# A four-sequence decoder layer: unread bf16 products at ten of TensorE's waits

## The diff under test

At ten places TensorE computes `n` products of a 128x128 part and a 128x512 tile of zeros, both bf16, into the bank that the next step is about to fill, and nobody reads them. For that the wait for the empty bank is moved ahead of the wait for the operand. The tile `warmb` is set by VectorE's first instruction, and TensorE waits for it once; the waits for the constants and the first weights move into the first projection. The first row tile's transposes move ahead of the wait for the tables.

```diff
+WARM = {(0, "proj", 0): 11, (0, "kt", 0): 36, (0, "kt", 1): 13, (1, "at", 0): 6, (1, "wo", 0): 8, (2, "kt", 0): 14, (2, "kt", 1): 14,
+        (2, "t2", 0): 12, (3, "t2", 0): 12, "rows": 42}
...
+        warmb = sb("warmb", [P, 512], BF16)
...
+            def warm(name, n=None):
+
+                for _ in range(WARM.get(name, 0) if n is None else n):
+                    mm(one(banks.of(name)), warmb[:, 0:P], warmb[:], start=True, stop=True)
+
             def project1(b):
                 F = fr(b)
+                banks.wait_empty(pe, (b, "proj", 0))
+                warm((b, "proj", 0))
+                if b == 0:
+                    pe.wait_ge(consts_made, 1)
+                    pe.wait_ge(ld_w1, 32)
                 pe.wait_ge(ld_xT[b], 16)
...
             def turn_k(b, t):
+                banks.wait_empty(pe, (b, "kt", t))
+                warm((b, "kt", t))
                 pe.wait_ge(packed_k, b * TT + t + 1)
...
-            def turn4(name, src):
+            def turn4(name, src, ready, count):
                 banks.wait_empty(pe, name)
+                warm(name)
+                pe.wait_ge(ready, count)
...
-            def rows(b, name, rhs):
+            def rows(b, name, rhs, *turned):
                 banks.wait_empty(pe, name)
+                warm(name)
+                for earlier in turned:
+                    banks.wait_emptied(pe, earlier)
...
-            pe.wait_ge(consts_made, 1)
-            pe.wait_ge(ld_w1, 32)
+            pe.wait_ge(warmb_made, 1)
...
             def turn_rows(i):
-                pe.wait_ge(ld_xg[i % 4], 16 * (i // 4 + 1))
                 if i:
                     pe.wait_ge(xe_ready, i)
+                else:
+                    for _ in range(WARM["rows"]):
+                        mm(psA[:, 1, :], warmb[:, 0:P], warmb[:], start=True, stop=True)
+                pe.wait_ge(ld_xg[i % 4], 16 * (i // 4 + 1))
...
+            turn_rows(0)
             pe.wait_ge(tables_made, 1)
-            turn_rows(0)
             turn_rows(1)
...
+            v.memset(warmb[:], 0.0).then_inc(warmb_made, 1)
```

More of the change, by code:

```diff
@@ L539, in decoder_kernel @@
         consts_made = sem("consts_made")
+        warmb_made = sem("warmb_made")
         pads_made = sem("pads_made")
@@ L704, in fill @@
                 ins.then_inc(banks.filled[banks.of(name)], 1)
+            def warm(name, n=None):
+                for _ in range(WARM.get(name, 0) if n is None else n):
+                    mm(one(banks.of(name)), warmb[:, 0:P], warmb[:], start=True, stop=True)
             def project1(b):
                 F = fr(b)
+                banks.wait_empty(pe, (b, "proj", 0))
[3 more added lines that the diff above has]
+                    pe.wait_ge(ld_w1, 32)
                 pe.wait_ge(ld_xT[b], 16)
                 for t in range(TT):
-                    banks.wait_empty(pe, (b, "proj", t))
+                    if t:
+                        banks.wait_empty(pe, (b, "proj", t))
                     o = two(banks.of((b, "proj", t)))
@@ L735, in turn16 @@
             def turn16(name, src):
-                banks.wait_empty(pe, name)
                 o = two_bf16(banks.of(name))
@@ L746, in turn_q @@
             def turn_q(b, t):
+                banks.wait_empty(pe, (b, "qt", t, 0))
+                warm((b, "qt", t, 0))
                 pe.wait_ge(packed_q, b * TT + t + 1)
                 for s in range(2):
+                    if s:
+                        banks.wait_empty(pe, (b, "qt", t, s))
                     turn16((b, "qt", t, s), lambda j: fr(b).qpack[:, t, 32 * s + 2 * j:32 * s + 2 * j + 2, :].rearrange("p a c -> p (a c)"))
@@ L753, in max_scores @@
                 F, name = fr(b), (b, "max", n)
+                banks.wait_empty(pe, name)
+                warm(name)
                 if n == 0:
@@ L784, in scoresT @@
                 F = fr(b)
+                banks.wait_empty(pe, (b, "exp", g, 0))
+                warm((b, "exp", g, 0))
                 if g % (G1 // 2) == 0:
@@ L874, in front @@
                 elif step == "at":
-                    pe.wait_ge(attn1, b + 1)
-                    turn4((b, "at", 0), fr(b).att1)
+                    turn4((b, "at", 0), fr(b).att1, attn1, b + 1)
                 elif step == "wo":
@@ L879, in front @@
                         pe.wait_ge(ld_w1o, 16)
-                    banks.wait_emptied(pe, (b, "at", 0))
-                    rows(b, (b, "wo", 0), wo1)
+                    rows(b, (b, "wo", 0), wo1, (b, "at", 0))
                 elif step == "a2t":
-                    pe.wait_ge(att2_ready, b + 1)
-                    turn4((b, "a2t", 0), fr(b).att2)
+                    turn4((b, "a2t", 0), fr(b).att2, att2_ready, b + 1)
                 elif step == "x1t":
-                    pe.wait_ge(x1_ready, b + 1)
-                    turn4((b, "x1t", 0), fr(b).x1)
+                    turn4((b, "x1t", 0), fr(b).x1, x1_ready, b + 1)
                 elif step == "xm":
-                    banks.wait_emptied(pe, (b, "a2t", 0))
-                    banks.wait_emptied(pe, (b, "x1t", 0))
-                    rows(b, (b, "xm", 0), fr(b).q2T)
+                    rows(b, (b, "xm", 0), fr(b).q2T, (b, "a2t", 0), (b, "x1t", 0))
             def values3_project(b, t):
@@ L918, in scores3 @@
                 QK3 = bk(b).QK3
+                banks.wait_empty(pe, (b, "s3", 2 * c))
+                warm((b, "s3", 2 * c))
                 pe.wait_ge(summed3[b], 3 + c)
@@ L922, in scores3 @@
                 for a in range(2):
-                    banks.wait_empty(pe, names[a])
+                    if a:
+                        banks.wait_empty(pe, names[a])
                     q, k = QK3[:, G3 + 2 * c + a, :], QK3[:, (2 * c + a) // REP3, :]
@@ L932, in turn_p @@
             def turn_p(b, c):
+                banks.wait_empty(pe, (b, "pt3", 2 * c))
+                warm((b, "pt3", 2 * c))
                 pe.wait_ge(norm3[b], c + 1)
@@ L957, in out3 @@
                 t, half = n // 2, n % 2
+                if half == 0:
+                    banks.wait_empty(pe, (b, "wo3", t))
+                    warm((b, "wo3", t))
                 if n == 0:
@@ L963, in out3 @@
                 name = (b, "wo3", t)
-                if half == 0:
-                    banks.wait_empty(pe, name)
                 for h in range(half * H3 // 2, (half + 1) * H3 // 2):
@@ L974, in logits @@
                     pe.wait_ge(ld_gate, 16)
+                banks.wait_empty(pe, (b, "lg", 0))
+                warm((b, "lg", 0))
                 banks.wait_emptied(pe, (b, "t2", 0))
@@ L999, in back @@
                 if step == "t1":
-                    pe.wait_ge(xn_ready[0], b + 1)
-                    turn4((b, "t1", 0), bk(b).xnb)
+                    turn4((b, "t1", 0), bk(b).xnb, xn_ready[0], b + 1)
                 elif step == "v3":
@@ L1014, in back @@
                 elif step == "t2":
-                    pe.wait_ge(xn_ready[1], b + 1)
-                    turn4((b, "t2", 0), bk(b).xn2)
+                    turn4((b, "t2", 0), bk(b).xn2, xn_ready[1], b + 1)
                 elif step == "lg":
```

## The program it belongs to

```python
x = _layernorm(x + _L0_attn_ref(x, wq, wk, wv, wo, lambda_q1, lambda_k1, lambda_q2, lambda_k2))  # 32 heads of 8, two softmaxes
x = _layernorm(x + _L0_xattn_ref(x, ctx_1024, Wq, bq, Wk, bk))  # softmax(q k^T), x_m = x @ attention^T
x = _layernorm(x + _L0_ffn_ref(x, norm1_w, norm2_w, wq, wk, wv, wo, gate_w, w1, w3, w2))

def _L0_ffn_ref(...):
    h = hidden_states + attention(rmsnorm(hidden_states, norm1_w), wq, wk, wv, wo)  # 16 heads of 128, causal
    return h + moe(rmsnorm(h, norm2_w), gate_w, w1, w3, w2)                         # top 2 of 8 experts, F = 512
```

## Where the time went without the edit

| what | value |
| --- | --- |
| time, median of 3 (lowest to highest) | 904.83 us (904.09 to 904.92) |
| the profiled execution's own time | 902.3 us |
| its span in the trace | 900.6 us |
| TensorE busy | 744.1 us, 83% |
| VectorE, ScalarE, GpSimd busy | 444.4, 323.6, 279.1 us |
| mean granted clock | 0.915 |
| chain of waits, TensorE's share | 59% (VectorE 20%, ScalarE 10%, issue 5%, GpSimd 4%) |
| clock in 12 to 16, 16 to 20, 20 to 32 us | 1.00, 0.68, 0.50 (TensorE's work stops at 13.2 us) |
| clock in 32 to 36, 36 to 48 us | 0.69, 1.00 |
| clock in 208 to 212, 212 to 216, 228 to 232 us | 0.57, 0.50, 0.50 |
| clock in 692 to 696, 696 to 700, 700 to 704 us | 0.66, 0.50, 0.56 |
| clock in 716 to 720, 720 to 724, 724 to 744, 748 to 752 us | 1.00, 0.57, 0.50, 1.00 |
| waits before the transposes of xn2, blocks 2 and 3 | 3.5 and 3.5 us |
| eight products of L714 at full clock, at 39.71 us | 2.37 us |
| transposes of block 3 at 721.19 us, logits at 723.27 us | 1.13 us, 1.89 us |

### Its profile

How to read it: one execution, slowest core, us unless ns; L and a number is a source line. 1 busy time by engine, 2 the same in 40 slices (tenths; PEclk the granted TensorE clock), 3 DMA queues, 4 the chain that set the end, 5 groups by cost and what they waited for, 6 DMA issues and landing times.

```text
span 900.6 us, 12231 instructions
## 1 busy us (share of the span) xinstructions
PE 744.1 (83%) x4479; PEld 479.1 (53%) x4479; DVE 444.4 (49%) x1063; ACT 323.6 (36%) x680; POOL 279.1 (31%) x290
## 2 busy tenths in 40 slices
PE   3778788985868999977989996788888829999995
PEld 1524333344634556844545574577677615666664
DVE  4588765546675434777734424365542243322212
ACT  1256434524313664312466411346541002222221
POOL 5130000017232233305733204556631232333221
PEclk8779999997887999979999997899998858999999
DMA  9940003200000000000000006000030711111104
GB/s 229 204 78 3 9 3 142 79 17 24 7 3 1 3 2 1 12 1 19 8 3 1 1 1 210 0 25 1 1 129 12 234 48 36 48 48 48 36 24 151
DMA packets 31258, 42.82 MB, mean 48 GB/s; under 512 B 3744, under 2 KB 22944, under 8 KB 30944
## 3 DMA queue, kind: packets, MB, share of 16 engines
q1 hardware_dynamic: 28080, 33.51, 13.5%
q0 software_dynamic: 2976, 8.17, 2.9%
q10 hardware_dynamic: 144, 0.36, 0.1%
HBM read 27.00 MB, written 14.63 MB: 46 GB/s over the span
## 4 chain that ended last, share of the span: by engine, by line
PE 59%; DVE 20%; ACT 10%; issue 5%; POOL 4%; DMA 2%; SPq 0%; DVEq 0%; ACTq 0%; POOLq 0%
PE psS L1047 9%; DVE negmX L1162 5%; PE psK L967 5%; PE psK L1065 4%; PE psK L913 3%; PE psA L820 3%; ACT P3Y L1637 2%; PE psS L769 2%; PE psS L714 2%; PE psK L950 2%; PE psS L766 2%; PE psS L967 2%; PE psS L739 2%; PE psA L847 1%; DVE QK3Y L1337 1%
## 5 line engine op out<-in xcount | busy, mean ns | idle before, releaser
L1047 PE MATMUL psS<-ew,xeT 128*128 x184 | 85.6, 609 | 0.6 <-issue 0.6
L1162 DVE TENSOR_REDUCE negmX<-psS 128x4 f32<-128x1024 f32 (+1 forms) x62 | 73.8, 1218 | 9.7 <-PE psS L769 9.0
L1562 ACT ACTIVATE PTX<-psS 128x1024 f32<-128x1024 f32 x66 | 66.0, 1045 | 22.9 <-PE psS L795 22.4
L1760 POOL TENSOR_TENSOR rbY<-rbY,rope3s 128x512 f32<-128x512 f32 x30 | 38.2, 1274 | 100.7 <-ACT rbY L1625 100.7
L1484 DVE TENSOR_TENSOR hid<-sil,psS 128x512 f32<-128x512 f32 x23 | 15.8, 688 | 93.7 <-PE psS L1047 93.7
L1768 POOL TENSOR_TENSOR rc3Y<-sm3Y,neg 128x4 f32<-128x4 f32 x24 | 24.3, 1012 | 121.7 <-ACT P3Y L1637 121.7
L1637 ACT ACTIVATE P3Y<-psK,mx3Y 128x128 f32<-128x128 f32 x84 | 34.2, 420 | 63.2 <-DVE mx3Y L1332 63.2
L1047 PEld LDWEIGHTS psS<-ew,xeT 128*128 128x128 f32 x184 | 35.8, 196 | 36.7 <-issue 35.6
L913 PE MATMUL psK<-nTY,wq 128*128 128x256 f32 x160 | 46.9, 446 | 3.6 <-ACT P3Y L1637 3.6
L1748 POOL TENSOR_TENSOR rstd<-var,neghalf 128x2 f32<-128x2 f32 x8 | 5.6, 704 | 139.8 <-DVE var L1230 139.6
L1315 DVE TENSOR_TENSOR raY<-psK,rope3s 128x512 f32<-128x512 f32 x26 | 17.9, 690 | 53.2 <-ACT rbY L1625 53.0
(11 more groups left out here) (465 smaller groups left out, 1683.4 us busy)
## 6 DMA issues: line engine op xcount, KB each, us to landing
ew<-in_e SPq DMA_DIRECT2D x24, 512.0 KB, 7.0
xs_dram<-zrow SPq DMA_DIRECT2D x1, 8256.0 KB, 47.5
wq<-in_w3q SPq DMA_DIRECT2D x1, 2048.0 KB, 10.3
wo<-in_w3o SPq DMA_DIRECT2D x1, 2048.0 KB, 8.3
yg<-y_dram SPq DMA_DIRECT2D x8, 256.0 KB, 4.4
out<-acc SPq DMA_DIRECT2D x8, 128.0 KB, 1.7
xTsX<-in_xT SPq DMA_DIRECT2D x3, 256.0 KB, 4.0
xsX<-in_x SPq DMA_DIRECT2D x3, 256.0 KB, 3.2
```

Source lines behind the costliest of these rows:

```text
L1047: last = mm(psS[:, i % 2, lo // 2:lo // 2 + F], xeT[:, i % 2, k * P:(k + 1) * P], w[:, lo + k * F:lo + (k + 1) * F], start=(k == 0), stop= ...
L1162: empty(v.tensor_reduce(fr(b).negm[:, half, t, :, s, j:j + pairs], two(banks.of(name)).rearrange("p (a j k) -> p a j k", a=2, j=pairs), AX ...
L1562: empty(a_.activation(F.PT[:, (3 * g + c) % PTN, :], two(banks.of(name)), ACT.Exp, scale=HD1 ** -0.5), name)
L1760: p_.tensor_tensor(S.rb[:, i], S.rb[:, i], rope3s[:, 1, :].unsqueeze(1).broadcast_to([P, 2, T]), ALU.mult)\
```

## A guess before measuring

TensorE's waits and the half-clock work behind them were taken to bound the chain; the terms made 13.4 us, of which 12.3 was taken since VectorE and GpSimd bound parts: 892.5 us, between 887.5 and 898.5.

## Measured

Faster: a run takes 0.98% less time than it did.

On the first chip the changed kernel took 895.46 us (median of 4, 895.37 to 897.21) against 904.88 us (904.09 to 905.15) for the kernel before: ratio 0.9902, 95% interval 0.9885 to 0.9919. The ratios and their intervals are those of the measurement and not quotients of the medians. The change makes the kernel faster in both. How much depends on the kernel before: its executions on the other chips lie between 896.9 and 905.6 us (one slow execution of 1017.8 us, at a granted clock of 0.724, is left out), and on the first chip all four lay above 904 us.

What follows compares the result with a forecast made beforehand.

Steps and rivals of the forecast that it cites:

- The start: First eight products, 5.00 us against 2.37 at full clock: 2.4 us less if eleven unread products fit before the input.
- The first keys: First key and query transposes, at clock 0.50 until about 34.5 us: 2.5 us less.
- The handover from 200 to 232 us: GpSimd's additions carry most of the chain; only key transposes and the eight products behind them gain: 2.0 us.
- Sequence 2's norm and what follows: Third block's norm, its logits and what follows to 703 us: 2.0 us less.
- Last transposes and logits: Last block's transposes and logits: 1.2 us less.
- The expert stage: First eight expert products, 6.51 us against 3.44 for the next eight, plus the row transposes: 3.3 us less.
- the three terms: Third block's norm to 703 us, last block's transposes and logits, and expert products with row transposes: 2.0 + 1.2 + 3.3 us.
- The other side: Clock does not rise for the unread products; the 42 and 36 overrun their waits: about 915 us; slower 0.04.

Runs made afterwards that it cites:

- products in the middle alone: Unread products only at the four places between sequences 1 and 2 (6, 8, 14, 14), against the kernel before: 901.13 us, ratio 1.0017.

## Afterwards

### Why the prediction was right in its direction and missed in several of its terms

The main cause of the gain is that wide unread products keep TensorE's array busy in its waits, so that the work behind several of them runs at 2.4 instead of 1.2 GHz. Shown: with no product at any place the kernel took 903.40 us, ratio 1.0038 to the kernel before; with the same number of products 8 columns wide 903.49 us, ratio 1.0033; with the full products, on another chip, 895.61 us, ratio 0.9962. The products are thus worth 0.76%, 6.8 us, give or take some 0.3%; the two codes were not timed on one chip. The forecast was 892.5 us, 12.3 us less; the first comparison gave 895.46 us, 9.4 us less.

**Where the kernel before stood.** On the first chip its executions took 904.1 to 905.2 us. On three others the same code had medians of 899.1 to 899.5 us and reached 905.6 us. The first comparison's 9.4 us hold some 2.6 us more than the products gave, although the change with neither products nor tile of zeros, its moved waits and earlier first row tile alone, came out 1.0044 of the kernel before rather than below it. Whether the first chip is slower with this code or its four executions all fell at the slow end by chance, no run shows. So it is in part luck that the time fell into the forecast range of 887.5 to 898.5 us: it was reckoned from 904.8 us, and where the kernel before had its median at 899.14 us, the changed code still took 895.61 us, 0.38% or 3.5 us less and not 12.3.

**The start: forecast 2.4 us, right.** Eleven products before the input lands brought the first eight projection products from 5.00 to 2.62 us, and GpSimd's first addition came 2.26 us earlier. (The two figures that the forecast took the term from, 5.00 and 2.37 us, differ by 2.6 us, not 2.4.)

**The first keys: forecast 2.5 us, came to 1.7.** The forecast that 36 products fit into the 10.4 us wait before the first key transposes at full clock was right (7.93 us). What it had wrong is that the clock stays up: 2.66 us remained idle behind them, the clock fell near 22.2 us, and the 13 unread products that followed took 4.59 us. VectorE had the second keys ready at 26.3 us and TensorE came to them at 26.7 us. In another execution of the same code those 13 took 2.97 us after the same idle time. The Trainium skill, page "TensorE: Matmul & The Clock Gate", section "Part 1: The HAM clock gate", says that the window of the activity monitor runs freely and does not restart with a kernel, so that the number of slow products at a kernel's start differs from run to run. These two traces agree with it some 22 us in, with 4.59 and 2.97 us for the same products.

**Losses and gains with no product near.** The lead over the kernel before, the time by which the same piece of the chain of waits comes earlier in the changed kernel's trace, fell from 3.6 to 2.1 us between 97 and 107 us. The idle time there is the same (1.84 against 1.85 us), but this time the clock fell after it; the window behind it, before and after:

```profile
100.00:104.00 4.00, 2.37 (x16) 0.65 (x14) 3.58 (x7) 1.54 (x5) 0.00 (x0) 1.00 0.00 0
```

```profile
100.00:104.00 4.00, 3.17 (x14) 0.66 (x18) 0.24 (x1) 2.71 (x3) 0.00 (x0) 0.58 0.00 0
```

(The columns are busy time of TensorE, its weight loads, VectorE, ScalarE and GpSimd, then clock, DMA share and GB/s.) In the second trace of the changed kernel this window is at 1.00 again. Between 232 and 667 us, where the change puts no product either, the lead grew from 3.1 to 6.4 us. That is not shown to be a gain of the change: 2.5 us of it are gone when the changed kernel is set against the other trace of the kernel before, in which the output products of sequence 2 began at 670.41 instead of 672.90 us. The forecast had no term for any of this.

**The handover from 200 to 232 us: forecast 2.0 us, came to 0.4 in the trace.** The products before the key transposes were to keep the clock for the eight behind them, and did (3.53 to 1.80 us). They also hurt in two ways. TensorE was done earlier with what comes ahead of the normed rows, so its unfilled wait for them grew from 1.05 to 4.45 us, and eight projection products behind it took 3.62 instead of 1.89 us. With products in this stretch alone the wait was 4.45 us too, and without any product 0.84 us. The 14 unread products therefore began only at 223.15 us, when VectorE's keys were 0.9 us from ready:

```profile
218.86 1.09 PE L872 MATMUL psA<-ident,x1X 128*128 128x128 f32 x4 [4.45 <-DVE x1X L1275]
219.74 3.62 PE L943 MATMUL psK<-nTY,wq 128*128 128x256 f32 x8
223.15 3.38 PE L716 MATMUL psS<-warmb 128*128 128x512 bf16 x14
226.37 1.06 PE L756 MATMUL psS<-identb,kpackX 128*128 128x128 bf16 x16
```

```profile
223.84 0.18 DVE L1184 COPY kpackX<-lobX 128x128 bf16<-128x128 bf16 x1
```

```profile
220.55 0.66 PE L840 MATMUL psA<-ident,x1X 128*128 128x128 f32 x4 [1.05 <-DVE x1X L1233]
221.04 1.89 PE L913 MATMUL psK<-nTY,wq 128*128 128x256 f32 x8
226.93 1.89 PE L739 MATMUL psS<-identb,kpackX 128*128 128x128 bf16 x16 [3.99 <-DVE kpackX L1142]
```

The first fence is TensorE's timeline, the second VectorE's, the third TensorE's in the kernel before: the last piece of the keys is written at 224.02 us, and TensorE transposes them 2.35 us later. The overrun took back what the clock gave: the lead over the kernel before was 2.67 us at the projection of sequence 2, 0.56 us at that transposition and 3.1 us when the eight products behind it were done. With products in this stretch alone the kernel took 901.13 us, 1.9 us below the code without any, but its trace has gained nothing at this spot, and the difference is within the noise. The forecast also took the work behind all its waits to run at half clock. In the trace of the kernel before, the four transposes at 201.17 us behind the first wait of this stretch took 0.66 us, as at full clock, and the eight products at 207.36 us took 2.63 us, where they take 1.9 us at full clock.

**Sequence 2's norm and what follows: forecast 2.0 us less, came to 1.4 us more in the trace.** This is the step that failed in sign. It read the time at half clock from 692 to 703 us as something that goes away. Up to the start of the 64 output products the lead did grow, from 6.41 to 7.58 us, and then 2.62 us of it went. The clock was high until about 691.2 us (0.90 in 688 to 692 us) and fell there, between short idle spells of TensorE behind the 12 products. In the kernel before it was back at 1.00 when the 64 products began; here it lay at 0.50 over the first of them, and they took 16.69 instead of 14.07 us. The windows of the kernel before, and of the changed kernel:

```profile
700.00:704.00 4.00, 3.17 (x13) 2.52 (x11) 1.55 (x7) 0.00 (x0) 2.10 (x3) 0.56 1.05 380
704.00:708.00 4.00, 4.00 (x20) 3.54 (x19) 0.00 (x0) 0.00 (x0) 1.83 (x2) 1.00 1.05 372
```

```profile
696.00:700.00 4.00, 3.92 (x9) 3.19 (x10) 0.00 (x0) 0.00 (x0) 1.92 (x2) 0.50 1.08 391
700.00:704.00 4.00, 4.00 (x17) 3.37 (x16) 0.00 (x0) 0.00 (x0) 0.00 (x0) 0.82 1.04 349
```

With the products at the end alone those 64 took 16.71 us. But without any product, and the waits moved, they took 16.12 us, and with products in the middle alone 14.06 us. So only 0.6 us sets the traces with the 12 products apart from the one without any; the rest hangs on when the clock fell in each trace, and what sets that is open.

**Last transposes and logits: forecast 1.2 us, came to 0.9**, from 4.96 to 5.82 us of lead. The transposes fell from 1.11 to 0.66 us, the logits from 1.88 to 1.37 us.

**The expert stage: forecast 3.3 us, came to 2.1.** The eight products fell from 6.51 to 3.69 us as forecast. Mis-sized was the filling: the clock was already at 0.50 when the 42 products before the first gathered rows began (720 to 728 us), so they took 12.16 us instead of 8.8. The first gather, issued at 730.34 us, lands 2.8 us after its issue by the profile's median, at 733.1 us; the transposes of its rows began at 734.74 us, 1.6 us late. At the very end 1.0 us of the lead went again, as the clock fell in the wait for the home-sent rows (0.86 and 0.71 in 876 to 884 us, where it had been 1.00). Products at the end alone, before the norms' transposes of sequences 2 and 3 and before the gathered rows, saved 1.4 us against the code without any, where the three terms had 6.5 us together.

**The other side.** The forecast named 915 us for a clock that does not rise. It rose in both long fillings that began at half clock, the 11 at the start (0.40 us each, and full clock behind them) and the 42 (0.91 in 728 to 732 us, then 1.00), so this did not happen; its milder form, products that overrun the operand by 0.4, 2.4 and 1.6 us, did.

### What to carry to other kernels

Filling a wait pays for the work right behind it if the clock is high when the operand arrives and the filling does not reach past that moment. Size it by the wait at its new length, since work ahead of it has become faster too, and by the clock at which the filling starts: 42 products that were to take 8.8 us took 12.16. Look for the next unfilled wait behind a filled one: here it grew from 1.05 to 4.45 us, and the work behind it ran at half clock. Where the clock decides, one trace and four executions are one draw: run the same code without the filling, and the kernel before, often enough to see their spread.

### What the runs showed of the hardware

Identical code spread over 8 to 9 us on one core: the kernel before took 896.9 to 905.0 us in 29 executions on one chip (22 of them below 901.3, the other 7 above 903.5) and 897.0 to 905.6 us in 23 on another. After the same idle time of 2.65 us the granted clock fell in two traces and not in a third. Products of zeros count as activity: during the 42 before the gathered rows the clock went from 0.50 to 1.00, and with the same 42 products 8 columns wide, over within 1.3 us, it was still 0.50 at 740 to 744 us.
